# Layer 1's routing and shared expert moved into the convolution's steps

## The edit

The stage between the convolution and the experts of layer 1 is gone. A lag W, three steps after the modulation, is added to the convolution, so it has 14 steps instead of 13. In it the shared expert of one group runs, and its tiles get their slots: each pair of experts has an open page of 128 rows, ranks within the group come from one matmul with the strictly lower triangle and eight with ones, and where a page runs over new pages are taken (`new_pages`, `move_over`, `next_page`). GpSimd scatters the group's 8 tiles in the same step. The table in DRAM and its write and read are gone, as is the transposed copy kept for the shared expert. The choice of two takes 16 links instead of 27, with the exponential off its chain until the weights. All steps are written out instead of looped, and each engine's order within a step and the use of the 8 PSUM banks are new. Which experts belong to which page is worked out once at the end (`page_experts`). The attention, layer 0 and the experts' phase are as before.

```diff
@@ -1429,33 +1420,21 @@
-def convolution_phase(nc, ctx, env, m0, m1, pairs):
+def convolution_phase(nc, ctx, env, m0, m1):
...
-    A, B, L, M, Y, Z = 3, 2, 1, 0, -1, -2
+    A, B, L, M, Y, Z, W = 3, 2, 1, 0, -1, -2, -3
...
+        def gate(c, half):
+            if on(c, W):
+                copied(pe, c - 1, "x4T", half)
+                dst, done = fill(c, "gate", half)
+                nc.tensor.matmul(dst[:, :], m1.w.shared_gu[:, 0, :], xn4T[:, half * 512:(half + 1) * 512],
+                                 start=True, stop=True).then_inc(done, 1)
+        def shared_up(c, half):
+            if on(c, W):
+                copied(pe, c - 1, "x4T", half)
+                dst, done = fill(c, "shared_up", half)
+                nc.tensor.matmul(dst[:, :], m1.w.shared_gu[:, 1, :], xn4T[:, half * 512:(half + 1) * 512],
+                                 start=True, stop=True).then_inc(done, 1)
+        def shared_down(c, half):
+            if on(c, W):
+                copied(pe, c, "shared_up", half)
+                dst, done = fill(c, "shared_down", half)
+                for t in range(4):
+                    last = nc.tensor.matmul(dst[:, t * D:(t + 1) * D], hidden[:, half, t * P:(t + 1) * P],
+                                            m1.w.shared_down[:, 0, :], start=(t == 0), stop=(t == 3),
+                                            skip_group_check=True)
+                last.then_inc(done, 1)
...
+        def rank(c):
+            if on(c, W):
+                pe.wait_ge(pairs_made, 2 * (c + W) + 2)
+                dst, done = fill(c, "rank", 0)
+                picked = pairs[(c + W) % 2].rearrange("p t e -> p (t e)")
+                nc.tensor.matmul(dst[:, 0:COLS], w.before[:, :], picked[:, :], start=True, stop=False,
+                                 skip_group_check=True)
+                for back_by in range(1, GT + 1):
+                    last = nc.tensor.matmul(dst[:, back_by * CL:COLS + CL], w.ones_bf[:, :],
+                                            picked[:, 0:COLS + CL - back_by * CL], start=False,
+                                            stop=(back_by == GT), skip_group_check=True)
+                last.then_inc(done, 1)
+        def step(c):
+            up(c, 5)
+            rank(c)
+            up(c, 7)
+            gate(c, 0)
+            up(c, 1)
+            project(c, 0)
+            spectrum(c, 0)
...
+        def silu(c, half):
+            if on(c, W):
+                if on(c - 1, W):
+                    copied(act, c - 1, "shared_up", half)
+                src, done = full(act, c, "gate", half)
+                nc.scalar.activation(gate_s[:, half, :], src[:, :], ACT.Silu).then_inc(done, 1)
+        def copy_ranks(c):
+            if on(c, W):
+                need(act, slot_pool, SLOT_POOL * (c + W - 1) + 2)
+                src, done = full(act, c, "rank", 0)
+                nc.scalar.activation(rank_rows.rearrange("p t e -> p (t e)")[:, :], src[:, 0:COLS + CL], ACT.Copy
+                                     ).then_inc(done, 1)
...
+        def pick_two(c):
+            if on(c, Z):
+                below = soft[:, :, 0:E]
+                chain(nc.vector.scalar_tensor_tensor(out=mark[:, :, :], in0=below, scalar=0.0, in1=power,
+                                                     op0=ALU.is_equal, op1=ALU.mult))
+                chain(nc.vector.tensor_reduce(col(FIRST), mark[:, :, :], AX.X, ALU.max))
+                chain(nc.vector.tensor_tensor(one[:, :, :], mark[:, :, :], wide(col(FIRST)), ALU.is_equal))
...
+                nc.vector.tensor_tensor(col(CODE), col(FIRST), col(SECOND), ALU.add).then_inc(choice, 1)
+                chosen[0] += 1
+        def name_pair(c):
+            if on(c, Z):
+                q = c + Z
+                dve.wait_ge(choice, CHOICES * q + EXPONENTS)
+                need(dve, slot_dve, SLOT_DVE * (q - 1))
+                if q > 1:
+                    full(dve, c - 1, "rank", 0)
+                into = pairs[q % 2][:, :, :]
+                nc.vector.tensor_tensor(into, w.pair_code[:, :].unsqueeze(1).broadcast_to([P, GT, CL]),
+                                        col(CODE).unsqueeze(2).broadcast_to([P, GT, CL]), ALU.is_equal
+                                        ).then_inc(pairs_made, 2)
...
+        def new_pages(c):
+            if on(c, W):
+                q = c + W
+                dve.wait_ge(slot_pool, SLOT_POOL * q + 1)
+                link(nc.vector.scalar_tensor_tensor(out=taken[:, :], in0=row(SUM), scalar=float(P - 1),
+                                                    in1=row(TOP), op0=ALU.add, op1=ALU.subtract))
+                link(nc.vector.tensor_scalar(taken[:, :], taken[:, :], 7, None, ALU.logical_shift_right))
+                link(nc.vector.tensor_scalar(row(NEW), taken[:, :], float(P), None, ALU.mult))
+                dve.wait_ge(slot_pool, SLOT_POOL * q + 2)
+                link(nc.vector.tensor_tensor(over[:, :, :], ranks[:, :, :], each(row(TOP)), ALU.is_ge))
+                link(nc.vector.tensor_tensor_scan(row(T1), row(ONE), row(NEW), 0.0, ALU.mult, ALU.add))
+                first = 0.0 if q == 0 else page_to[:, q - 1, CL - 1:CL]
+                link(nc.vector.tensor_scalar(page_to[:, q, :], row(T1), first, None, ALU.add))
+        def slots(c):
+            if on(c, W):
+                q = c + W
+                dve.wait_ge(slot_pool, SLOT_POOL * q + 6)
+                link(nc.vector.tensor_tensor(ranks[:, :, :], ranks[:, :, :], pairs[q % 2][:, :, :], ALU.mult))
+                link(nc.vector.tensor_reduce(slot[:, :], ranks[:, :, :], AX.X, ALU.add))
+                link(nc.vector.tensor_copy(m1.slot_i[:, q * GT:(q + 1) * GT], slot[:, :]))
+        def hide(c, half):
+            if on(c, W):
+                if on(c - 1, W):
+                    full(dve, c - 1, "shared_down", half)
+                copied(dve, c, "gate", half)
+                src, done = full(dve, c, "shared_up", half)
+                nc.vector.tensor_tensor(hidden[:, half, :], src[:, :], gate_s[:, half, :], ALU.mult
+                                        ).then_inc(done, 1)
+        def add_shared(c, half):
+            if on(c, W):
+                q = c + W
+                src, done = full(dve, c, "shared_down", half)
+                need(dve, rows_out[q % 2], 16 * GT * (q // 2))
+                at = q * GT + 4 * half
+                nc.vector.tensor_tensor(rows[q % 2][:, 4 * half:4 * half + 4, ROW:m1.ROWX], by_seq(src),
+                                        X[:, at:at + 4, :], ALU.add).then_inc(done, 1)
+        def page_experts():
...
+            dve.wait_ge(slot_pool, SLOT_POOL * (NSTEP - 1) + 3)
+            lane = w.lane_slot[:, 0:1]
+            link_page(nc.vector.tensor_scalar(page_in[:, :, :], page_to[:, :, :], lane, None, ALU.is_le))
...
+        def step(c):
+            add_back_even(c)
+            add_back_odd(c)
+            statistics4(c)
+            moments4(c)
+            filter_spectrum(c, 0)
+            filter_spectrum(c, 1)
+            hide(c, 1)
+            normalise3(c, 0)
+            shift4(c)
+            add_bias(c, 0)
+            normalise3(c, 1)
+            add_shared(c, 1)
+            new_pages(c)
+            add_experts(c)
+            hide(c, 0)
+            add_bias(c, 1)
+            add_shared(c, 0)
+            take_logits(c)
+            pick_two(c)
+            name_pair(c)
+            statistics3(c)
+            slots(c)
+            multiply(c, 0)
+            weigh_two(c)
+            multiply(c, 1)
+            fold(c)
+            moments3(c)
+        for c in range(-A, NSTEP - W):
+            step(c)
+        page_experts()
...
+        def place(c):
+            if on(c, W):
+                q = c + W
+                need(pool, slot_dve, SLOT_DVE * q)
+                need(pool, slot_pool, SLOT_POOL * q)
+                copied(pool, c, "rank", 0)
+                step_done(nc.gpsimd.tensor_tensor(row(SUM), rank_rows[:, GT, :], row(BASE), ALU.add))
+                step_done(nc.gpsimd.tensor_tensor(ranks[:, :, :], rank_rows[:, 0:GT, :], each(row(BASE)), ALU.add))
+        def move_over(c):
+            if on(c, W):
+                q = c + W
+                pool.wait_ge(slot_dve, SLOT_DVE * q + 6)
+                link(nc.gpsimd.tensor_tensor(page_from[:, q, :], page_to[:, q, :], row(NEW), ALU.subtract))
+                link(nc.gpsimd.tensor_tensor(row(DIFF), page_from[:, q, :], row(TOP), ALU.subtract))
+                link(nc.gpsimd.tensor_tensor(over[:, :, :], over[:, :, :], each(row(DIFF)), ALU.mult))
+                step_done(nc.gpsimd.tensor_tensor(ranks[:, :, :], ranks[:, :, :], over[:, :, :], ALU.add))
+        def next_page(c):
+            if on(c, W) and c + W < NSTEP - 1:
+                link(nc.gpsimd.tensor_scalar(row(T2), row(NEW), 0.0, None, ALU.is_gt))
+                link(nc.gpsimd.tensor_tensor(row(T2), row(T2), row(DIFF), ALU.mult))
+                step_done(nc.gpsimd.tensor_tensor(row(BASE), row(SUM), row(T2), ALU.add))
```

(133 more changed lines are left out.)

666 lines of the change are left out of this document (379 added, 287 removed).

## What the kernel has to compute

```python
x = L0_attn_x
x = x + _L0_attn_ref(_layernorm(x, axis=-1), ...)
x = x + _L0_ffn_ref(_layernorm(x, axis=-1), ...)
x = x + _L1_attn_ref(_layernorm(x, axis=-1), ...)     # the convolution
x = x + _L1_ffn_ref(_layernorm(x, axis=-1), ...)

def _L1_attn_ref(x, ...):
    x_proj = x @ in_w + in_b
    h = jax.nn.gelu(x @ mod_w1 + mod_b1, approximate=False)
    modulated = x_proj * (h @ mod_w2 + mod_b2)
    x_fft = jnp.fft.rfft(modulated.transpose(0, 2, 1), n=Lx)
    k_fft = jnp.fft.rfft(kernel, n=Lx)
    y = jnp.fft.irfft(x_fft * k_fft[None], n=Lx).transpose(0, 2, 1)
    return y @ out_w + out_b

def _L1_ffn_ref(x, gate_w, w1, w2, w3, w1s, w2s, w3s):
    xt = x.reshape(bs * slen, dim)
    scores = jax.nn.softmax(xt @ gate_w.T, axis=1)
    top_scores, sel = jax.lax.top_k(scores, 2)
    ...  # each chosen expert e: (silu(xe @ w1[e]) * (xe @ w3[e])) @ w2[e], xe = score * x
    hs = jax.nn.silu(xt @ w1s[0]) * (xt @ w3s[0])
    out = hs @ w2s[0]                                  # the shared expert
    return out.at[token_idx].add(out_routed).reshape(bs, slen, dim)
```

## Baseline

| what | before |
|---|---|
| median of the runs | 1388.4 us |
| profiled execution, and its span | 1384.4 us, 1382.6 us |
| mean granted TensorE clock | 0.922 |
| busy over the span: TensorE, VectorE, ScalarE, GpSimd | 81%, 64%, 43%, 53% |
| back transform of the 8 groups, first and last start | 845.2 and 1056.1 us |
| weights of it, per group | 4 matmuls of 128x512 |
| busy TensorE, VectorE, GpSimd from 1202 to 1382 us (experts of layer 1) | 160.2, 112.1, 94.0 us of 180 |

### One profiled run, no edit

How to read it: one execution, slowest core, us unless ns; L and a number is a source line. 1 busy time by engine, 2 the same in 40 slices (tenths; PEclk the granted TensorE clock), 3 DMA queues, 4 the chain that set the end, 5 groups by cost and what they waited for, 6 DMA issues and landing times. The chain is left out here.

```text
span 1382.6 us, 32151 instructions
## 1 busy us (share of the span) xinstructions
PE 1120.5 (81%) x9138; PEld 835.0 (60%) x9139; DVE 889.5 (64%) x2521; ACT 599.0 (43%) x1398; POOL 737.3 (53%) x969
## 2 busy tenths in 40 slices
PE   1599999999999974888999879888883366299996
PEld 0477777777777642555666456767762134188885
DVE  4487888888888645323666367778775643066664
ACT  1166667676766551112444124444432111154442
POOL 5477777777787532772666323322111057555554
PEclk9899999999999987999999779899996589599998
DMA  9555656565656419841222162323010522333331
GB/s 207 134 128 136 144 139 150 137 149 140 149 141 148 117 32 287 248 131 38 80 75 75 35 185 62 93 91 96 16 32 16 139 72 104 104 96 107 100 98 43
DMA packets 174016, 154.72 MB, mean 112 GB/s; under 512 B 22713, under 2 KB 160684, under 8 KB 168704
## 3 DMA queue, kind: packets, MB, share of 16 engines
q1 hardware_dynamic: 161344, 132.39, 37.5%
q0 software_dynamic: 10560, 21.27, 4.5%
q10 hardware_dynamic: 2048, 0.27, 0.2%
HBM read 82.79 MB, written 67.53 MB: 109 GB/s over the span
## 5 line engine op out<-in xcount | busy, mean ns | idle before, releaser
L715 DVE TENSOR_REDUCE neg_max<-s 128x2 f32<-128x512 f32 (+1 forms) x384 | 246.0, 676 | 13.0 <-PE s L287 12.8
L504 ACT ACTIVATE probs<-st 128x512 f32<-128x512 f32 x384 | 215.6, 596 | 63.2 <-PE st L310 60.1
L774 POOL TENSOR_SCALAR_AFFINE_SELECT probs<-probs 128x512 f32<-128x512 f32 x256 | 158.9, 636 | 85.7 <-ACT probs L504 85.3
L287 PE MATMUL s<-Ks,Qs 128*128 128x128 bf16 (+1 forms) x1536 | 156.1, 225 | 34.2 <-DMA Qs<-zeros_bf 32.9
L1280 PE MATMUL e_gb<-e_gu,e_xsT 128*128 x522 | 178.6, 453 | 0.5 <-DVE e_h L1335 0.2
L310 PE MATMUL st<-Qs,Ks 73*128 73x256 bf16 (+1 forms) x1024 | 151.4, 251 | 3.3 <-DMA Qs<-shiftT 0.5
L287 PEld LDWEIGHTS s<-Ks,Qs 128*128 128x128 bf16 (+1 forms) x1536 | 116.1, 100 | 60.6 <-DMA Qs<-zeros_bf 25.0
L1139 POOL DMA_INDIRECT e_sorted_x<-e_stage,e_slot_i x128 | 123.4, 964 | 47.6 <-issue 33.8
L1317 ACT ACTIVATE e_gate<-e_gb,e_xs 128x128 f32<-128x128 f32 (+1 forms) x261 | 94.3, 397 | 113.4 <-PE e_gb L1280 113.4
L944 PE MATMUL e_r<-xT,e_shared_gu 128*128 (+1 forms) x192 | 97.4, 647 | 56.1 <-DVE logits L1086 27.4
L1240 POOL DMA_INDIRECT out<-e_ys,e_at x91 | 89.4, 983 | 76.8 <-issue 37.0
(11 more groups left out here) (206 smaller groups left out, 2185.6 us busy)
## 6 DMA issues: line engine op xcount, KB each, us to landing
Ks<-k_parts SPq DMA_DIRECT2D x96, 192.0 KB
Qs<-q_parts SPq DMA_DIRECT2D x96, 192.0 KB
e_sorted_x<-pad SPq DMA_DIRECT2D x8, 1560.0 KB, 9.2
e_xs<-e_sorted_x SPq DMA_DIRECT2D x41, 264.0 KB, 2.8
e_stage<-table SPq DMA_DIRECT2D x32, 264.0 KB, 5.0
k_parts<-parts SPq DMA_DIRECT2D x32, 192.0 KB, 2.1
q_parts<-parts SPq DMA_DIRECT2D x32, 192.0 KB, 2.4
e_xf<-e_sorted_x SPq DMA_DIRECT2D x22, 256.0 KB, 2.9
```

The source lines that it names most:

```text
L287: last = nc.tensor.matmul(dst[:, at:at + P], Qs[p][rows, h0 + h, t * P:(t + 1) * P], Ks[p][rows, h0 + h, k * P:(k + 1) * P], start=(at == ...
L504: nc.scalar.activation(probs[g][:, part * 512:(part + 1) * 512], st_bank[i % ST_BANKS][:, :], ACT.Exp, scale=scale).then_inc(exp_done, 1)
L715: nc.vector.tensor_reduce(by_tile[:, t, h1:h1 + nh], s_bank[i % S_BANKS][:, 0:nh * (t + 1) * P].rearrange("p (h k) -> p h k", h=nh), AX.X, ...
L774: nc.gpsimd.affine_select(out=tile, in_=tile, compare_op=ALU.is_ge, fill=0.0, base=0, pattern=[[0, GH], [1, P]], channel_multiplier=-1).th ...
```

## Timing with the edit

Run time went down by 4.4%.

The kernel after the change takes 1327.7 us (median of 4 runs, 1323.0 to 1330.3) against 1388.2 us before; the ratio is 0.9557 with a 95% interval of 0.9528 to 0.9586, so 60 us less. The profiled execution took 1330.3 us with a span of 1328.5 us, the longest of the four.

The account below looks back on a forecast made before the run. The prediction took TensorE to bound the convolution, VectorE close behind, and GpSimd's scatters to order the stage after it: 1388.4 - 92 - 3 + 32 + 3 = 1328 us, 1325 with better orders, 8 times in 10 between 1300 and 1348.

Parts of the forecast that it names:

- the steps without new work and the orders: Convolution steps: new orders may win or lose some idle time in all steps; a few us better, 1328 to 1325 us.
- the shared expert's price in the full steps: Five full modulation steps: 6.4 us more TensorE work a group lengthens each, giving back 5 x 6.4 = 32 us.
- the drain: Convolution's last steps, 28 us each, wait on chains and have room: the other three shared-expert steps add 3 us.
- The stage that goes: Between convolution and experts' first load: of 115 us about 23 stay for the last group, 92 are saved.
- a shorter last choice: At the end of the convolution: the shorter choice of two experts saves 2 or 3 us.
- TensorE bounds the full step: Full convolution step: TensorE rises from 27.0 to 34.4 us busy; with 2 to 3 us idle, about 36.5 us.
- VectorE's share: Full step: VectorE loses 11 links, gains shared-expert operations and slots, about 27 us in all, below TensorE.
- The other side: GpSimd's scatters delay its two deviations by 10 us in 8 steps: steps 45 us, total 1395; chance of slower 0.03.

## Afterwards

### Why the prediction was right or wrong

**The main cause.** Before, a stage of 115 us stood between the convolution and the experts, in which GpSimd issued 64 scatters at 1.27 us each and TensorE was busy for less than half of the time. The change issues them inside the convolution's steps, where GpSimd had been busy for 9.5 of 32 us. With 56 of the 64 scatters put back behind the last step, 49 more than the change leaves there, the kernel took 1373.0 us, on a chip on which the kernel before took 1384.4 us: a ratio of 0.9916 where the change alone has 0.9557, which is 50 us. (The differences of runs in this section are such differences of ratios, times 1388.2 us.) From the last router matmul to the first experts the traces have 123.1 us before and 38.1 us after, 85 us less. Of these, 71 us are the last scatters themselves: from the first of 64 to the experts 85.1 us passed before, from the first of the last group's eight 14.5 us after, and 56 scatters at 1.27 us are 71 us. The other 14 us lie between the last router matmul and that scatter: 38.0 us before, with the choice, the counting over all tiles and the slots, and 23.6 us after, with the choice, the last group's slots and the eight scatters of the group before it. The convolution up to the last router matmul gave 22 us back. With the 2 us that the experts' phase lost, 61 us remain, and 60 us were measured.

**The total of 1325 us, range 1300 to 1348.** Right: 1327.7 us. But the terms of the sum were off, and that they cancelled was luck: the stage saved 10 us less than forecast, the steps without new work and the orders came out 13 us worse (10 us lost where 3 us were to be gained), the experts' phase lost 2 us that had no term, while the shared expert's price in the full steps was 22 us lower, and 1 us instead of 3 in the drain.

**The stage that goes, 92 us saved, and 3 us for a shorter last choice.** Right in kind, 10 us too large: 85 us instead of 95. The prediction left 23 us for the last group, as 8 us for ranks and pages, 10 us for eight scatters and 5 us for landing and load. The scatters, the landing and the load came as said (14.5 us together, where 15 were set). But the group before the last had scatters still to do: its slots stood behind the last choice in VectorE's order, and GpSimd took no work of the last group until those eight scatters were out. With the slots computed ahead of the choice in the last three steps the kernel took 1318.9 us (ratio 0.9495), 9 us less, and GpSimd's waits of 6.3 and 9.2 us fell to 1.2 us each.

**The shared expert's price in the steps, 5 x 6.4 = 32 us.** This is the term that was mis-sized most: the five steps grew by 10.2 us in sum. The work itself was sized well, 6.3 us of TensorE a group. The prediction took a full step of 30.1 us with 27 us of TensorE and added work to it while keeping the idle time. The step of 30.1 us was an average with the drained last one, of 20.9 us; the five full ones took 30.3 to 33.0 us and had 4 to 5 us of idle time each, not 2 to 3. Two things then absorbed the new work. TensorE's idle time in the five steps fell from 22.5 to 10.9 us. And its busy time rose by 21.8 us only, from 136.4 to 158.2 us, so about 10 us of the 32 came back from the old matmuls, which found the higher clock more often (0.98 granted instead of 0.92; the 10 us are what is left over and no count of their own). Before, for example, TensorE waited 3.7 us ahead of the transposes and then ran its 16 transposes in 3.62 us; after, most of them take 0.60 us for four. How much of the idle time went because there was more work to fill it, and how much because of the shorter choice and the new orders, no run separates; the short choice alone, put into the kernel before, took 3.8 us from the same five steps.

That TensorE bounds the full step was true of one step in five. Doubling the shared expert's gate and up matmuls, 17.5 us in five steps, cost 7 us (1334.1 us, ratio 0.961): 3.3 us for 3.5 us in step 7, where TensorE had no idle time, and 0.9 to 1.5 us, 4.5 us in sum, in the other four, where its longest wait is for VectorE. Cutting the shared expert's matmuls to a small rest did not shorten the kernel but made it 9 us longer (1332.2 us, ratio 0.9623), with a granted clock of 0.87 instead of 0.96 in the steps. VectorE's share was set too low as well: about 27 us were forecast, and a full step has 30.7 us, about 3 us of which are the normalisation being held up by GpSimd's addition of the output bias. With that addition moved away from it the seven steps took 217.6 instead of 224.4 us in the trace, and the kernel 1319.7 us, 4 us less, though by the intervals of the times alone this is not clear of noise.

**Steps without new work, taken as unchanged or a few us better.** Wrong: the stretch up to the first back transform and the step behind it, which has no shared expert yet, grew by 6.2 and 4.2 us. In the second of them TensorE does the same matmuls in 29.4 instead of 26.5 us, at a granted clock of 0.85 instead of 0.94, and VectorE's first four normalisations take 4.67 us beside GpSimd's additions. The new orders are laid out for full steps and seem to cost in the others; no run took this apart, so the cause is open. These 10 us are nearly half of what the convolution gave back.

**The choice, 2 to 3 us.** Too small as a term by itself. The short choice put alone into the kernel before brought 10 us (1376.0 us, ratio 0.9931, interval 0.9904 to 0.9959). In the full step traced before, the choice stood on the chain of waits; once it is short, the modulation's matmuls end almost as late, so the 21 us that eight steps at 2.6 us would give did not come.

**The other side, scatters that hold up the two deviations by 10 us in every step, 1395 us.** The order exists and the delay came, but small: in the chain of a full step the eight scatters stand ahead of both deviations.

```profile
959.87 1.63 POOL e_sorted_x L2232
...
969.86 0.96 POOL e_sorted_x L2232
971.25 1.68 issue
973.22 1.65 POOL c_rstd L2158
...
976.71 4.06 DVE xn L1889 x4
980.77 0.61 DVE xn L2060
981.52 1.09 PE c L1561 x4
```

(Chain of waits of the kernel after: start us, us, what.) With seven of eight scatters taken from the steps, the seven steps lost 4.6 us in sum, 0.9 to 1.8 us in each of three and next to nothing in the others: steps of 35.4 and 35.8 us became 34.0 us, so the rest of the step is only that little shorter than this chain. In the drain, where TensorE has little to do, the same order cost about 10 us.

### What to carry to other kernels

Work that fills a stage by itself because one slow engine issues it is worth moving under a stage bound by other engines: here 49 scatters cost 62 us behind the steps and 15 us where the change puts them, of which under 5 us are for the 35 in steps full of other work and about 10 us for the 14 in the drain. Take the length of a full step from full steps, not from an average with the drain, because the idle time in it decides what added work costs: 3.5 us more cost 3.3 us in a step without idle time and 0.9 to 1.5 us in steps with some 3 us of it. An order that fits the full step can cost as much in the last steps as it brings elsewhere; there, put first what the slow engine waits for.

### What the runs showed of the hardware

Less work on TensorE can cost time. With about 5 us of the shared expert's matmuls a group taken out, gaps stood between TensorE's matmuls, and the 32 matmuls of 128x128 behind them took 6.58 us instead of 3.82 us, at a granted clock of 0.50. The granted clock of the steps fell from 0.96 to 0.87, and the kernel became 9 us longer.

VectorE's normalisation from SBUF to SBUF waits for GpSimd. Four of them took 1.10 us beside GpSimd's small work and 4.14 us while GpSimd added 128x512 and 128x1024 elements for 1.28 and 2.35 us. With the larger addition moved to a later place in the step they took 2.10 us. The Trainium skill, "SBUF — State Buffer", "Who interferes with whom", describes a port pair that the two engines share as an exclusive lock held for a whole instruction; by that rule, the trace agrees, since 4.14 us is 1.10 us and most of the two additions.

Scatters seem to be held in the same way, if less. In the full steps of the kernel after most took 0.96 us, but the one that started at 959.87 us beside VectorE's multiplication of the modulation took 1.63 us, and the one at 963.07 us beside the addition and the subtraction behind it took 1.43 us. In the six traces of kernels with scatters in the steps all 19 scatters of more than 1.2 us overlap a VectorE instruction with both inputs in SBUF, but 27 of the 92 that overlap one took their usual 0.96 us, the one at 961.81 us among them. That the two belong together was read from their times and not tested.
